# Weighting the values four key tiles at a visit in a masked attention kernel

**Profile.** How to read it: one execution, slowest core, us unless ns; L and a number is a source line. 1 busy time by engine, 2 the same in 40 slices (tenths; PEclk the granted TensorE clock), 3 DMA queues, 4 the chain that set the end, 5 groups by cost and what they waited for, 6 DMA issues and landing times.

```text
span 269.8 us, 5262 instructions; the slowest of 8 cores (267.4 to 269.8 us)
## 1 busy us (share of the span) xinstructions
PE 252.0 (93%) x1980; PEld 177.3 (66%) x1980; DVE 210.9 (78%) x372; ACT 193.6 (72%) x329; POOL 80.0 (30%) x54
## 2 busy tenths in 40 slices
PE   7499999269999999999999999999999999999994
PEld 7366899268776666666666666666666666666652
DVE  2669764317888889898898888988889888898961
ACT  1264320407999898988989889888888888889840
POOL 2271076101117802959210167851001010000101
PEclk9869999858999999999999999999999999999999
DMA  6792899997000020020235730101100000030001
GB/s 153 245 281 82 170 220 196 203 229 172 1 0 2 0 80 0 2 79 2 78 117 119 149 89 29 54 2 58 61 0 1 4 0 2 0 119 0 0 5 60
DMA packets 12458, 20.67 MB, mean 77 GB/s; under 512 B 2192, under 2 KB 6800, under 8 KB 12432
## 3 DMA queue, kind: packets, MB, share of 16 engines
q1 hardware_dynamic: 11568, 17.18, 26.1%
q0 software_dynamic: 864, 3.15, 3.9%
HBM read 9.31 MB, written 1.57 MB: 40 GB/s over the span
## 4 chain that ended last, share of the span: by engine, by line
PE 79%; SPq 7%; DMA 6%; DVE 3%; ACT 2%; issue 2%; POOL 0%; ACTq 0%; DVEq 0%
PE ps_t L685 36%; PE ps_o L704 20%; PE ps_s L673 16%; SPq L257 7%; DMA ks<-xb 3%; DMA xb<-in_x 3%; PE ps_s L640 2%; PE ps_o L640 2%; DVE xb L476 1%; PE ps_o L712 1%; PE ps_o L653 1%; PE ps_o L616 1%; ACT prob L423 1%; DVE k_parts L489 1%; ACT k_parts L394 1%
## 5 line engine op out<-in xcount | busy, mean ns | idle before, releaser
L423 ACT ACTIVATE prob<-prob,nmax 128x1024 f32<-128x1024 f32 x96 | 110.6, 1152 | 25.1 <-DVE nmax L550 18.8
L550 DVE CUSTOM_DVE_ANT_0 prob<-ps_s,mask 128x1024 f32<-128x1024 f32 x96 | 116.2, 1211 | 7.7 <-PE ps_s L673 7.7
L685 PEld LDWEIGHTS ps_t<-ident,prob 128*128 128x128 f32 x768 | 88.6, 141 | 50.3 <-issue 35.2
L685 PE MATMUL ps_t<-ident,prob 128*128 128x128 f32 x768 | 119.6, 280 | 0.3 <-ACT pT L430 0.3
L559 DVE COPY pT<-ps_t 128x512 f32<-128x512 f32 x98 | 67.7, 691 | 27.0 <-PE ps_t L685 27.0
L673 PE MATMUL ps_s<-ks,qs 96*128 96x512 f32 x192 | 68.4, 437 | 7.0 <-issue 7.0
L430 ACT COPY pT<-ps_t 128x512 f32<-128x512 f32 x94 | 55.0, 586 | 11.1 <-PE ps_t L685 6.0
L704 PE MATMUL ps_o<-pT,v 128*32 128x256 f32 x768 | 60.1, 390 | 0.0
L324 POOL TENSOR_TENSOR x_res<-o_sb,x_res 128x256 f32<-128x256 f32 x11 | 8.1, 732 | 113.4 <-DVE o_sb L574 113.4
L673 PEld LDWEIGHTS ps_s<-ks,qs 96*128 96x128 f32 x192 | 30.3, 193 | 8.2 <-issue 7.4
L345 POOL TENSOR_SCALAR mask<-adj_t 128x1024 f32<-128x1024 f32 x6 | 21.8, 3641 | 23.9 <-DVE mask L503 13.7
(11 more groups left out here) (54 smaller groups left out, 124.0 us busy)
## 6 DMA issues: line engine op xcount, KB each, us to landing
adj_t<-in_adj POOLq DMA_DIRECT2D x6, 512.0 KB, 3.8
ks<-k_parts SPq DMA_DIRECT2D x12, 192.0 KB, 4.0
ks<-xb SPq DMA_DIRECT2D x12, 192.0 KB, 6.1
qs<-q_parts SPq DMA_DIRECT2D x12, 192.0 KB, 6.4
qs<-xb SPq DMA_DIRECT2D x12, 192.0 KB, 3.0
x_res<-in_x SPq DMA_DIRECT2D x4, 384.0 KB, 3.1
xb<-in_x SPq DMA_DIRECT2D x3, 384.0 KB, 8.8
out<-x_res SPq DMA_DIRECT2D x3, 384.0 KB, 2.5
```

The costliest lines, as they stand in the source:

```text
L423: nc.scalar.activation(p[:], p[:], ACT.Exp, bias=nmax[pair % 2][:, s, h:h + 1], scale=-1.0, accum_out=rsum[pair % 2][:, s, h:h + 1]).then_ ...
L550: nc.vector.tensor_tensor_reduce(out=prob[u % P_SLOTS][:], in0=ps_s[:, b:b + 2, :], in1=mask[t % (2 * PAIR)][:].rearrange("p (a n) -> p a ...
L685: last = nc.tensor.transpose(ps_t[half][:, 0, P * k:P * (k + 1)], prob[u % P_SLOTS][:, cols], ident[:])
```

**Timings so far.**

| what | value |
| --- | --- |
| time, median of 3 runs | 270.93 us (270.29 to 271.35) |
| span of the profiled execution (slowest core) | 269.8 us; the eight cores 267.4 to 269.8 us |
| busy: TensorE, VectorE, ScalarE | 252.0 us (93%), 210.9 us (78%), 193.6 us (72%) |
| chain that ended last, share of the span | TensorE 79% (transposes L685 36%, weighting L704 20%, scores L673 16%) |
| VectorE, mean of one: masked maximum L550, copy L559 | 1211 ns, 691 ns |
| ScalarE, mean of one: exponentials L423, reading their sum L423, copy L430 | 1152 ns, 188 ns, 586 ns |

**Reference program.**

```python
B, N, D, H = 8, 1024, 384, 12           # HD = D // H = 32
h = maximum(layernorm(x), 0.0)
q, k, v = (split_heads(h @ W + b) for W, b in ((Wq, bq), (Wk, bk), (Wv, bv)))
scores = einsum('bhqd,bhkd->bhqk', q, k) / sqrt(HD) + beta * adj
scores = where(adj > 0, scores, -9e15)
probs = softmax(scores, axis=-1)
out = x + einsum('bhqk,bhkd->bhqd', probs, v)      # heads joined again
```

**Change tried.** In one step of every four, `weigh_values` is called for four key tiles in a row, at the same place between the two transposes; in the other three steps it isn't called. The last key tile of each four is done in the step in which it was done before, the other three one to three steps later. In the units of the pipeline that is 32 matmul records together once in four units, in place of 8 in each.

```diff
+WEIGH_TOGETHER = 4
...
                 if 0 <= u < UNITS:
                     turn_probs(u, 0)
                 n, k = divmod(step - WEIGH_AT - GROUP_UNITS + 1, NT)
-                if 0 <= n < GROUPS:
-                    weigh_values(n, k)
+                if 0 <= n < GROUPS and (k + 1) % WEIGH_TOGETHER == 0:
+                    for together in range(k + 1 - WEIGH_TOGETHER, k + 1):
+                        weigh_values(n, together)
                 if 0 <= u < UNITS:
                     turn_probs(u, 1)
```

**After the run.** The kernel now needs 2.5% more time.

The changed kernel takes 277.49 us (median of 4 runs, 276.82 to 278.14) against 270.69 us for the kernel before (median of 4, the three of the table above and one more): a ratio of 1.0252 with a 95% interval of 1.0224 to 1.028. It is slower by 6.8 us.

The account below looks back on a forecast made before the run. TensorE bounded the kernel before; after the change a chain of waits through TensorE, VectorE and ScalarE, about 8.9 us per four units, would add +0.5 to +0.6 us in 21 periods, +10 to +13 in all: 282 us, range 274 to 289.

Parts of the forecast that it names:

- TensorE bounded the kernel before, and the others had little to spare: In the units: TensorE busy 20.00 of 20 us; ScalarE needs 1.93 us and VectorE 1.90 of each 2.07 us unit.
- joined visits are cheaper: TensorE's weighting: each joined visit costs 0.43 us in place of 0.57, four about 1.87 instead of 2.28, saving 0.41.
- the ring, link by link: Longest chain around four steps: weighting, transposes, scores, VectorE's copy and maximum, ScalarE's exponentials and copy, back to the weighting.
- the work in hand: What VectorE and ScalarE still have to do when the 32 matmuls begin; said to set the size within 274 to 289 us.
- the length of the ring: The longest chain around four units sums to 8.8 us, about 8.9 with hand-overs, against 8.3 before plus about 0.1.
- hand-overs: Passing work between engines along the four-unit chain: lengthens it from 8.8 us to about 8.9.
- the total: Whole kernel: +0.5 to +0.6 us in each of 21 four-unit periods, so +10 to +13 us; 282 us expected.
- start and tail stay as they are: Before the first run of weightings and after that of step 96: no change in time.
- The strongest way to the other side: Slots bridge the run, TensorE stays busy, 0.41 us is kept 21 times: about 262 us; faster by over 0.5%: chance 0.09.

**Why the prediction was right in its direction and too high by 4.5 us.**

**The main cause.** The change made TensorE's own work smaller and the kernel 6.8 us slower, because the weighting now comes in runs of four visits (calls of `weigh_values`), 1.87 us long, and a run lies in series with the latencies of VectorE and ScalarE. They form a ring, a chain of waits from one run to the next: behind the run come the transposes that VectorE needs to start again, then VectorE's copy and masked maximum, ScalarE's exponentials and its copy, and that copy empties the one PSUM bank that TensorE needs before it gets to the next run. VectorE runs out of work as the run ends and stands idle for 1.2 to 1.5 us behind it; in the light units, the three of four that have no visit, TensorE stands still for ScalarE's copy (0.4 us). One turn of this ring takes 8.63 us for four units, where the kernel before took 8.37: 5.1 us over 20 periods. The last period, in which the scores run out, adds 1.2, and the tail 1.1. With the run cut to half its length and everything else left in place, each period lost the whole 0.87 us by which the run was shorter, although TensorE had waits that could have swallowed it, and the kernel took 256.88 us. With two key tiles at a visit the run is 1.00 us, and the kernel is faster than the one with single visits: 267.07 us against 271.42.

**Right: TensorE bounded the kernel before, and the others had little to spare.** It was busy 20.00 of 20 us there. Taking half of the exponentials away from that kernel left it at 270.81 us against 271.42, while the same cut brought the changed kernel from 277.49 to 271.74, from a ratio to the kernel before of 1.0252 down to 1.0002. A latency that costs nothing before the change is on the path after it.

**Right, but too small: joined visits are cheaper.** A single visit took 0.57 us from start to start and four together took 1.87 (144.81 to 146.68), so 0.41 us were saved in four units, as forecast. The prediction put at nothing what the units without a visit save: their two transposes follow one another and take 0.79 us, where with a visit between them they took 0.53 + 0.41 = 0.94. That is 0.15 three times, so TensorE's own work fell from 8.37 to about 7.5 us in four units. It didn't show in the time, because the ring holds none of these pairs.

**Right: the ring, link by link.** The prediction followed a chain from the run over the transposes behind it, VectorE's copy and maximum, ScalarE's exponentials and copy, and back over three pieces of TensorE's work to the next run. The trace after has just these links, in this order. One thing was pictured otherwise: the prediction had VectorE and ScalarE wait during the run, and made the size hang on the work that they have in hand when it begins. VectorE had a copy and a maximum in hand, which lasted until the run ended (146.74 against 146.68). Its wait stood behind the run and ended with the transposes there, so the work in hand did not set the size.

**Mis-sized: the length of the ring.** The prediction made it 8.8 us, with hand-overs 8.9; it took 8.63. Two terms were too long, because durations were added where distances between starts count. For ScalarE's exponentials and the reading of their sum it put 1.34 us, 1.152 + 0.188, but the copy behind them started 1.15 us after they did (150.21 to 151.36): reading the sum overlaps. For VectorE's copy it put 0.69 us, and the next maximum could start 0.61 after it. The 0.1 us added for hand-overs was for the most part in the other distances already. Together that is 0.19 + 0.08 + 0.1 = 0.37, less about 0.1 for what the sum had forgotten or put too short: a reciprocal of 0.1 us in every second period, which is 0.05 on average, and 0.03 at ScalarE's copy. The four units before, forecast at 8.4 with a share of the output's transposes, took 8.37. So the forecast was +0.5 to +0.6 a period, and 20 of the 21 periods had +0.26.

**Partly luck: the total.** The shorter ring takes nearly 6 us off the forecast of +11. The last period gave some of it back: it was counted like the others but is dearer, +1.2 us (8.11 against 6.92), since the kernel before gets shorter there, with no scores left to make, and the changed one goes on waiting. The tail gave back 1.1. That the total was only 4.5 us too high owes something to these two.

**Missed, but small: start and tail stay as they are.** The tail grew by 1.1 us, because the run that now stands at its head holds four visits. The start was 1.5 us shorter on the profiled core, and 1.2 of that stood before the first weighting and is scatter between cores.

**The strongest way to the other side did not come about:** that two score slots would bridge a run of four and keep TensorE busy. Nor did TensorE stay quite free of waits with a run of two: eight units of that kernel took 16.28 us, against 16.74 with single visits, but its pieces without a wait add up to about 15.5. And behind the ring that binds four at a visit stands a second one, not foreseen: VectorE's copy, two maxima, and the scores that wait for a slot. With ScalarE's exponentials halved it held the period at 8.38 us, well above TensorE's own work of about 7.5. So four at a visit only came out even with the kernel before, at 271.74 us.

**And the place between the two transposes isn't the cause.** With the run put behind the second transposes, where ScalarE gets its work ahead of it, the kernel took 287.43 us, 10 us more: there the second transposes had to wait for one more of ScalarE's copies, a wait that the run covers when it stands ahead of them.

The timeline shows a gap that comes back in every period on the engine that should be saturated. The Trainium skill, in "Perfetto Trace Analysis", section "Optimization Strategy", takes such a repeated bubble as a possible sign that there isn't enough buffer space for the next tile. The trace agrees as far as it goes: 19 waits of 0.4 us for one PSUM bank in 160 us; no run gave the kernel a second bank. The same page of the Trainium skill, in "Identifying the Most-Contended Engine", says that matmul busy share is not a good measure of how close TensorE is to its roofline. The trace agrees: with two tiles at a visit it shows TensorE busy 159.97 of 160 us, while eight units took 16.28 us for pieces of about 15.5.

**What to carry to other kernels.**

In a software pipeline, joining work on the bounding engine puts a longer piece in series with the latencies of the other engines. Write down the ring that goes through the joined piece, through every engine once and back over the buffer that has to come free, and compare its length with what the same number of steps take now. Here 1.00 us of joined work won 1.6%, and 1.87 us lost 2.5%, although it saves TensorE more of its own time. Whether a second bank or more score slots would move this limit was not tried. Add up such a ring from distances between starts in a timeline, and not from mean durations: two overlaps of 0.19 and 0.08 us, in each of 21 periods, were most of the error of this forecast. And don't take a busy share of 100% as proof that an engine has no waits: compare the distances between the starts of like pieces.

**What the runs showed of the hardware.**

- A visit of four matmuls in column strips costs more between transposes than behind another such visit. Around a single visit the weight loads stood idle for 0.17 us ahead of it and for 0.41 us behind it, with no wait for another engine ("issue"), and it took 0.57 us; inside a run each further visit took 0.43 us ((1.87 - 0.57) / 3). The four transposes ahead of a visit took 0.53 us, and eight in a row 0.79, so these are 0.15 dearer too (0.53 + 0.41 - 0.79). A visit set apart so costs about 0.29 us more than a joined one. The gaps are the same around a run of 32 as around one of 8, so a run pays them once:

```profile
152.95 0.16 PEld L704 LDWEIGHTS ps_o<-pT,v 128*32 128x32 f32 x8 [0.17 <-issue]
...
153.52 0.42 PEld L685 LDWEIGHTS ps_t<-ident,prob 128*128 128x128 f32 x4 [0.41 <-issue]
```
```profile
153.47 1.45 PEld L705 LDWEIGHTS ps_o<-pT,v 128*32 128x32 f32 x32 [0.17 <-issue]
...
155.33 0.42 PEld L686 LDWEIGHTS ps_t<-ident,prob 128*128 128x128 f32 x4 [0.41 <-issue]
```

  The first fence is of the kernel before, the second of the changed one.
- Reading ScalarE's sum, 0.19 us on the page, cost its queue next to nothing where a copy followed: the copy starts 0.09 us after the reading does, 1.15 us after the exponentials that took 1.15 themselves.
- TensorE's waits of 0.4 us in each period left its granted clock at 1.00 (2.4 GHz) in the stretch from 160 to 180 us.
- TensorE's busy time can hide its waits: with four at a visit and half of the exponentials left out it was shown busy 160.00 of 160 us, while four units took 8.38 us for pieces of about 7.5.
